# Feed-forward's first product as three f32r products, and new ticks for the steps around it

## The diff under test

The third norm (r == 2) gets the same split into `tn_hi` and `tn_lo` as the other two, and `ff1` multiplies them with a split `w1_hi`, `w1_lo` by `mm3`. The split of the weights is a new step `wf`, once for each layer, three ticks after their load. The two halves of `ff1` and `ff2` are in neighbouring ticks, and the slot of `lnbuf` is free after the split. Folded keys and values have ticks of their own, counted from the chain's start, beside the norm; the tiles begin at tick 9 of the chain. In the unit loop, `va` (the product with the values) stands before `se` (the scores' mask and maximum) in the plan. Left out below are two new buffers (`w1_hi` and `w1_lo`, 128 x 512 f32r each), an assertion, and the tables that name the step `wf`.

```diff
@@ -182,7 +182,7 @@
     def layer_norm(l, r, g):
         while ln.full() or stat.full():
             yield []
-        j, before = ln.take(*(("pe_ff1", l, g, 3) if r == 2 else ("pool_tn", l, r, g)))
+        j, before = ln.take("pool_tn", l, r, g)
         x, _ = stat.take()
         yield [("ln_a", l, r, g, x)]
         yield [("ln_b", l, r, g, x)]
@@ -190,19 +190,16 @@
         stat.done(x)
         yield [("ln_c", l, r, g, x, j, before)]
         yield []
-        if r != 2:
-            ln.done(j)
+        ln.done(j)
         yield [("ln_d", l, r, g, j)]
-        return j
-
-    def feed_forward(l, g, j):
+
+    def feed_forward(l, g):
         yield []
-        yield [("ff1", l, g, 0, j), ("ff1", l, g, 1, j)]
-        yield []
-        ln.done(j)
-        yield [("ff1", l, g, 2, j), ("ff1", l, g, 3, j)]
-        yield []
-        yield [("ff2", l, g)] + ([("ld_ff", l + 1)] if g == NG - 1 and l + 1 < NLAYER else [])
+        yield [("ff1", l, g, 0), ("ff1", l, g, 1)]
+        yield [("ff1", l, g, 2), ("ff1", l, g, 3)]
+        yield [("ff2", l, g)]
+        if g == NG - 1 and l + 1 < NLAYER:
+            back.start(ff_weights(l + 1))
 
     def first_and_second(g, j):
         while stat.full():
@@ -218,8 +215,14 @@
         for piece in "abcdef gh":
             yield [("q1_" + piece, g)] if piece != " " else []
         if g == NG - 1:
-            yield [("ld_ff", 0)]
+            back.start(ff_weights(0))
         yield from layer_norm(0, 0, g)
+
+    def ff_weights(l):
+        yield [("ld_ff", l)]
+        yield []
+        yield []
+        yield [("wf", l)]
 
...
-    def folded(l, g):
+    def idle(ticks):
+        for _ in range(ticks):
+            yield []
+
+    def folded(l, g, cm0, cm1, vt0, vt1):
+
+        yield from idle(cm0)
         yield from hold("C")
-        for half in range(2):
-            yield [("cm", l, g, half)]
+        yield [("cm", l, g, 0)]
+        yield from idle(cm1 - cm0 - 1)
+        yield [("cm", l, g, 1)]
+        ready.add((l, g))
+        yield from idle(vt0 - cm1 - 1)
+        yield from hold("Vp")
+        yield [("vt", l, g, 0)]
+        yield from idle(vt1 - vt0 - 1)
+        yield [("vt", l, g, 1)]
+
+    def tiles_from(start, l, g, gap):
+        yield from idle(start)
+        while (l, g) not in ready:
             yield []
+        yield from tiles(l, g, gap)
 
     def cross(l, g, gap):
-        if l >= 0:
-            yield from beside(layer_norm(l, 1, g), joined([[]], folded(l, g)))
-        else:
+        if l < 0:
             yield from hold("C")
             yield [("ck", g)]
             yield []
-        yield from hold("Vp")
-        yield [("vt", l, g, 0)]
-        yield []
-        yield [("vt", l, g, 1)]
-        if (l, g) == (NLAYER - 1, NG - 1):
+            yield from hold("Vp")
+            yield [("vt", l, g, 0)]
+            yield []
+            yield [("vt", l, g, 1)]
+            hj = yield from tiles(l, g, gap)
+        elif (l, g) == (NLAYER - 1, NG - 1):
+            yield from beside(layer_norm(l, 1, g), folded(l, g, 1, 3, 5, 7))
             yield from last_tiles()
         else:
-            hj = yield from tiles(l, g, gap)
+            yield from beside(beside(layer_norm(l, 1, g), folded(l, g, 1, 3, 6, 8)), tiles_from(9, l, g, gap))
         if l < 0:
             yield from first_and_second(g, hj[0])
             return
-        j = yield from layer_norm(l, 2, g)
-        yield from feed_forward(l, g, j)
+        yield from layer_norm(l, 2, g)
+        yield from feed_forward(l, g)
         if l + 1 < NLAYER:
             yield from layer_norm(l + 1, 0, g)
         else:
@@ -450,10 +471,12 @@
             add("sc", l, u)
             add("sc", l, u + 1)
             add("ex", l, u)
+        if k >= 4:
+            add("va", *where(k - 4)[::2])
+        if more:
             add("se", l, u)
             add("se", l, u + 1)
         if k >= 4:
-            add("va", *where(k - 4)[::2])
             add("vo", *where(k - 4)[::2])
         if k == 0:
             back.start(cross(-1, 2, 3))
...
@@ -1012,17 +1038,19 @@
                                        start=True, stop=True)
                 mm.then_inc(up("pe_gh", l, what, half), 1)
 
-            def ff1(l, g, c, j):
+            def ff1(l, g, c):
                 ps, before = banks.take("ff1", l, g, c, free=("act_ff1", l, g, c))
                 on.wait_ge(*at(*before))
-                on.wait_ge(*at("ld_w12", l))
-                on.wait_ge(*at("act_ln", l, 2, g))
-                m = pe.matmul(ps[:, :], w1[:, 128 * c:128 * c + 128], lnbuf[:, j, :], start=True, stop=True)
+                on.wait_ge(*at("pool_wf", l))
+                on.wait_ge(*at("pool_tn", l, 2, g))
+                s, c1 = tok(g), slice(128 * c, 128 * c + 128)
+                m = mm3(ps[:, :], (w1_hi[:, c1], w1_lo[:, c1]), (tn_hi[:, s], tn_lo[:, s]))
                 m.then_inc(up("pe_ff1", l, g, c), 1)
 
             def ff2(l, g):
                 ps, before = banks.take("ff2", l, g, free=("dve_ff", l, g))
                 on.wait_ge(*at(*before))
+                on.wait_ge(*at("ld_w12", l))
                 for a in range(GT):
                     for c in range(4):
                         on.wait_ge(*at("act_ff1", l, g, c))
@@ -1203,9 +1231,8 @@
                 buf = lnbuf[:, j, :]
                 on.wait_ge(*at("pe_ln", l, r, g))
                 act.activation(buf, banks.at("ln", l, r, g)[:, :], ACT.Identity, bias=bias, scale=scale).then_inc(up("act_ln", l, r, g), 1)
-                if r != 2:
-                    on.wait_ge(*at("act_ln", l, r, g))
-                    act.copy(tn_hi[:, tok(g)], buf).then_inc(up("act_tn", l, r, g), 1)
+                on.wait_ge(*at("act_ln", l, r, g))
+                act.copy(tn_hi[:, tok(g)], buf).then_inc(up("act_tn", l, r, g), 1)
 
             def q1_a(g):
                 on.wait_ge(*at("pe_qt", g))
@@ -1259,7 +1286,11 @@
                 on.wait_ge(*at("pe_gh", l, what, half))
                 act.copy(dst, banks.at("gh", l, what, half)[:, :]).then_inc(up("act_gh", l, what, half), 1)
 
-            def ff1(l, g, c, j):
+            def wf(l):
+                on.wait_ge(*at("ld_w12", l))
+                act.copy(w1_hi[:, :], w1).then_inc(up("act_wf", l), 1)
+
+            def ff1(l, g, c):
                 on.wait_ge(*at("pe_ff1", l, g, c))
                 b = FFB + 4 * l + c
                 a = act.activation(hT[:, c, :], banks.at("ff1", l, g, c)[:, :], ACT.Relu, bias=cols[:, b:b + 1], scale=1.0)
@@ -1740,10 +1771,13 @@
                 pool.tensor_tensor(tv, tv, lrows[:, r, :].unsqueeze(1).to_broadcast([128, GT, DM]), ALU.add).then_inc(up("pool_ln", l, r, g), 1)
 
             def ln_d(l, r, g, j):
-                if r != 2:
-                    s = tok(g)
-                    on.wait_ge(*at("act_tn", l, r, g))
-                    pool.tensor_tensor(tn_lo[:, s], lnbuf[:, j, :], f(tn_hi[:, s]), ALU.subtract).then_inc(up("pool_tn", l, r, g), 1)
+                s = tok(g)
+                on.wait_ge(*at("act_tn", l, r, g))
+                pool.tensor_tensor(tn_lo[:, s], lnbuf[:, j, :], f(tn_hi[:, s]), ALU.subtract).then_inc(up("pool_tn", l, r, g), 1)
+
+            def wf(l):
+                on.wait_ge(*at("act_wf", l))
+                pool.tensor_tensor(w1_lo[:, :], w1, f(w1_hi[:, :]), ALU.subtract).then_inc(up("pool_wf", l), 1)
 
             def h_c(g, x, j):
                 h3 = lnbuf[:, j, :].rearrange("p (n d) -> p n d", n=GT)
```

More of the change, by code:

```diff
@@ L172, in schedule @@
     ln, stat = Slots(2), Slots(3)
-    held = set()
+    held, ready = set(), set()
     def add(*step):
@@ L497, in schedule @@
         assert place["co", l, g, GT - 1] < place["vt", l2, g2, 0]
+        assert place["vt", l, g, 1] < place["co", l, g, 0]
         if g == NG - 1:
@@ L533, in decoder_kernel @@
         w12 = sb("w12", [128, 1024])
+        w1_hi = sb("w1_hi", [128, FF], F32R)
+        w1_lo = sb("w1_lo", [128, FF], F32R)
         stage = sb("stage", [128, 2048])
@@ L1283, in scalar @@
                       wv=wv, vt=vt, ce=ce, ct=ct, ln_b=ln_b, h_b=h_b, lb_g=lb_g, ln_d=ln_d, q1_a=q1_a, q1_b=q1_b, q1_d=q1_d,
-                      q1_f=q1_f, qe=qe, v=v, ex=ex, te=te, vo=vo, gh=gh, ff1=ff1, lb_a=lb_a, lb_b=lb_b, lb_c=lb_c)
+                      q1_f=q1_f, qe=qe, v=v, ex=ex, te=te, vo=vo, gh=gh, wf=wf, ff1=ff1, lb_a=lb_a, lb_b=lb_b, lb_c=lb_c)
             for step, *where in plan:
@@ L1771, in nm @@
                     pool.tensor_tensor(P4[:, a, :, :], P4[:, a, :, :], r, ALU.mult).then_inc(up("pool_nm", l, u, a), 1)
-            do = dict(begin=begin, ln_n=ln_n, h_b=h_b, lb_g=lb_g, eg_a=eg_a, wm=wm, ck=ck, sw=sw, wv=wv, sm_a=sm_a, cd=cd, cn=cn, ln_c=ln_c, ln_d=ln_d, h_c=h_c,
+            do = dict(begin=begin, ln_n=ln_n, h_b=h_b, lb_g=lb_g, eg_a=eg_a, wm=wm, ck=ck, sw=sw, wv=wv, sm_a=sm_a, cd=cd, cn=cn, ln_c=ln_c, ln_d=ln_d, wf=wf, h_c=h_c,
                       h_d=h_d, q1_b=q1_b, nm=nm)
```

## What the kernel has to compute

```python
def step(t, p):
    skv, sq, sow, sob, ckv, cq, cow, cob, w1, b1, w2, b2, pg, pb = p
    tn = _ln(t, norm_g, norm_b)
    t = _mha(tn, tn, skv, sq, sow, sob, tgt_mask) + t      # 256 keys
    tn = _ln(t, norm_g, norm_b)
    t = _mha(src, tn, ckv, cq, cow, cob, src_mask) + t     # 64 keys, the context
    tn = _ln(t, pg, pb)
    t = t + (jax.nn.relu(tn @ w1 + b1) @ w2 + b2)          # 128 -> 512 -> 128
    return (t, None)
out, _ = jax.lax.scan(step, tgt, stacked)                  # six layers
```

## The kernel as it stood

| | us |
|---|---|
| median of 3 runs (lowest, highest) | 2638.18 (2636.53, 2638.45) |
| the profiled execution's own time | 2637.99 |
| its span in the profile | 2635.2 |
| TensorE busy (PE) | 2513.2 (95%) |
| TensorE weight load busy (PEld) | 2012.7 (76%) |
| VectorE busy (DVE) | 2202.2 (84%) |
| ScalarE busy (ACT) | 1923.3 (73%) |
| GpSimd busy (POOL) | 1503.4 (57%) |
| PE waiting for the norm's rows (DVE, L1498), 18 times | 18.1 |
| PE waiting for Vp to be copied out (DVE, L1409), 22 times | 14.1 |

### Its profile

One profiled execution on the slowest core, in us unless ns is written; L12 is line 12 of the kernel. 1 busy time (PEld: TensorE's weight loads), 2 busy tenths in 40 slices (PEclk: granted clock), 3 DMA queues, 4 the chain that ended last, 5 costly groups with the idle time before them and its releaser, 6 DMA issues.

```text
span 2635.2 us, 55307 instructions
## 1 busy us (share of the span) xinstructions
PE 2513.2 (95%) x20284; PEld 2012.7 (76%) x20284; DVE 2202.2 (84%) x6466; ACT 1923.3 (73%) x5162; POOL 1503.4 (57%) x1573
## 2 busy tenths in 40 slices
PE   7689999999999999999999999999999999999986
PEld 4477777788787788787788787788787788787764
DVE  6798887888888888888888888888888888888875
ACT  4367777887787887787787777787777787776752
POOL 4565565665565665565665565665565665565542
PEclk9799999999999999999999999999999999999998
DMA  3000000000000000000000000000000000000000
GB/s 105 9 13 25 9 18 1 13 22 10 10 18 1 14 22 9 10 19 1 13 22 9 10 19 1 13 22 9 10 18 1 14 22 17 10 1 1 5 5 8
DMA packets 20891, 37.31 MB, mean 14 GB/s; under 512 B 2256, under 2 KB 9296, under 8 KB 20624
## 3 DMA queue, kind: packets, MB, share of 16 engines
q1 hardware_dynamic: 20624, 33.79, 4.1%
HBM read 32.74 MB, written 1.05 MB: 13 GB/s over the span
## 4 chain that ended last, share of the span: by engine, by line
PE 70%; DVE 22%; ACT 3%; POOL 3%; issue 2%; DMA 0%; SPq 0%; POOLq 0%
PE ps L982 10%; PE ps L963 10%; PE ps L951 9%; PE ps L852 6%; PE ps L688 5%; PE ps L690 5%; PE ps L689 5%; DVE lnbuf L1498 5%; PE ps L996 5%; DVE work L1582 4%; PE ps L837 3%; PE ps L1029 3%; PE ps L1020 3%; DVE qk_lo L1561 2%; DVE pt L1592 2%
## 5 line engine op out<-in xcount | busy, mean ns | idle before, releaser
L1771 POOL TENSOR_TENSOR work<-work,rden 128x512 f32<-128x512 f32 x768 | 784.0, 1043 | 195.3 <-DVE rden L1588 195.1
L1244 ACT ACTIVATE work<-work,nmx 128x256 f32<-128x256 f32 x1536 | 761.7, 499 | 165.7 <-DVE nmx L1582 165.5
L1582 DVE CUSTOM_DVE_ANT_0 work<-ps,maskb,rowscale 128x256 f32<-128x256 f32 x1536 | 635.2, 480 | 37.5 <-PE ps L951 36.7
L1707 POOL TENSOR_TENSOR cwork<-cwork,cmx 128x1024 f32<-128x1024 f32 x95 | 180.8, 1903 | 468.3 <-DVE cmx L1427 468.3
L963 PE MATMUL ps<-ident,work 128*128 128x128 f32 x3072 | 403.9, 277 | 12.4 <-DVE nmx L1582 5.4
L963 PEld LDWEIGHTS ps<-ident,work 128*128 128x128 f32 x3072 | 343.5, 141 | 93.9 <-issue 66.6
L982 PE MATMUL ps<-pt,V 128*64 128x256 f32 x3072 | 374.1, 385 | 0.7 <-DVE qk_lo L1561 0.5
L1712 POOL TENSOR_TENSOR cwork<-cwork,crec 128x1024 f32<-128x1024 f32 x109 | 207.5, 1904 | 247.0 <-DVE crec L1441 246.9
L1230 ACT CAST qk_hi<-ps 128x512 fp32r<-128x512 f32 x384 | 219.1, 589 | 128.0 <-PE ps L690 115.3
L1592 DVE COPY pt<-ps 128x512 f32<-128x512 f32 x384 | 258.1, 678 | 51.5 <-PE ps L963 44.8
L1244 ACT ACTIVATION_READ_ACCUMULATOR work<-work,nmx 128x1 f32 x1536 | 291.1, 189 | 0.0
(11 more groups left out here) (219 smaller groups left out, 5108.5 us busy)
## 6 DMA issues: line engine op xcount, KB each, us to landing
wo<-in_wo SPq DMA_DIRECT2D x12, 256.0 KB, 2.8
stage<-in_cqT SPq DMA_DIRECT2D x6, 512.0 KB, 3.5
stage<-in_co SPq DMA_DIRECT2D x6, 512.0 KB, 3.6
w<-in_w SPq DMA_DIRECT2D x12, 256.0 KB, 3.0
stage<-in_wv SPq DMA_DIRECT2D x5, 512.0 KB, 5.6
stage<-in_wq SPq DMA_DIRECT2D x10, 256.0 KB, 3.6
stage<-in_wk SPq DMA_DIRECT2D x10, 256.0 KB, 3.3
G<-in_mask SPq DMA_DIRECT2D x8, 256.0 KB, 2.7
```

The costliest lines, as they stand in the source:

```text
L1244: e = act.activation(P4[:, a, h, :], P4[:, a, h, :], ACT.Exp, bias=nmx[:, x, c:c + 1], scale=-1.0, accum_out=den[:, x, c:c + 1])
L1582: k = dve.tensor_tensor_reduce(P4[:, a, h, :], ps[:, 256 * a:256 * a + 256], maskb[:, n, :], rowscale[:, n:n + 1], BIG, ALU.add, ALU.min, ...
L1771: pool.tensor_tensor(P4[:, a, :, :], P4[:, a, :, :], r, ALU.mult).then_inc(up("pool_nm", l, u, a), 1)
```

## A guess before measuring

TensorE was taken to bound the loop, busy 395.30 of 400 us. From 2638 us, 10.6 us saved by the products and 1 us added for bunched ticks and load gave 2628.5 us, range 2619 to 2637 us.

## Measured

Run time went down by 0.63%.

The changed kernel takes 2622.85 us (median of 6 runs, 2618.51 to 2623.37) beside 2638.31 us for the kernel before in the same measurement: a ratio of 0.9937, interval 0.9927 to 0.9947.

The account below looks back on a forecast made before the run.

Parts of the forecast that it names:

- 48 pairs x 0.22 us = 10.6 us from the products, which arrive nearly whole: First product of 24 feed-forwards: each f32 pair of 1.72 us becomes 1.50 us in f32r, saving 10.6 us, nearly all kept.
- The folded parts keep their ticks but in the last chain, so these should bring little: Folded keys at ticks 1 and 3, values at 6 and 8, a tick earlier in the last chain: little gain, no figure.
- The bunched ticks may leave VectorE late, 1 us off: Feed-forward halves and second product in three ticks running may delay VectorE for the next scores; with added load, 1 us lost.
- Casts and subtractions are free in the loop, and the last feed-forward pays 1.9 us and saves 1.5: Split work before the first product, 1.9 us: a free tick mostly covers it; the last feed-forward pays, regaining about 1.5 us.
- a price of changing over: The longer first slot of an f32r run, included in the 1.50 us for two trios of f32r products.

## Looking back

### Why the time was in the range, and the sum behind it was not

**The outcome.** The prediction was 2628.5 us (2619 to 2637) and faster; 2622.85 us was measured. The main cause of the gain is the schedule: the feed-forward is two ticks shorter, so that the next norm stands where TensorE finds its rows ready, and the folded keys and values have new ticks that keep this gain in the last chain. With all the new ticks and the old f32 products the kernel took 2627.04 us (0.9963 of before), and with the products alone at the old ticks it took 2640.92 us (1.0015). The split products add a part only on top of the ticks: 4.2 us by the medians, 6.9 us by the ratios (0.9963 and 0.9937), and 4.5 us in three layers in the middle of the loop. That the time fell in the range was luck: the products brought less than the 10.6 us that they were to bring, and the ticks, which were to cost 1 us, brought some 10.

**"48 pairs x 0.22 us = 10.6 us from the products, which arrive nearly whole": the step that failed.** The price was somewhat low; start to start a feed-forward's first product went from 3.53 to 2.94 us, 0.59 us where 0.44 was forecast; the second of its two f32 pairs held TensorE 1.81 us, not 1.72. Its way to the end was wrong. With the products alone, three layers in the middle of the loop gained 1.1 us of the 7.3 us saved, because the scores behind the second pair grew by 6.9 us: they waited for `qk_lo`, the low part of queries and keys, which comes by GpSimd, ScalarE and VectorE. Counted from the first scores of the group it was complete after 60.34 us with either kind of product, but the scores now started after 58.48 instead of 59.19 us. The pair had been filling that latency. With the new ticks the pair stands elsewhere, and more arrives: in three layers the products save 6.1 us and the transposes around them 1.9, and the second product loses 3.4. Two feed-forwards of the 24, not one, lie behind the loop. A busy share of 395.30 us in 400 us of the loop said that TensorE seldom stood still, not that each of its instructions could shrink without making a gap behind it. The Trainium skill, in "Perfetto Trace Analysis", section "Identifying the Most-Contended Engine", says that the matmul busy share is not a good measure of how close TensorE is to roofline. No run here measures that distance; what 98.8% busy hid here is the wait behind one instruction.

**"The folded parts keep their ticks but in the last chain, so these should bring little": failed.** It holds in the middle layers, which take 1189.7 us with the new ticks of the folded keys and values alone, as before. It overlooks the decoder's first chain, whose folded values and tiles come four ticks earlier; TensorE waits 3.3 us there for the low part of the norm. And in the drained end the last chain meets the steps of the last block (`last_block`) of the group before it. Beside the shorter feed-forward the old folded ticks make the end, from the last scores on, 11.9 us longer (127.6 against 115.7 us), and the kernel 11 us slower (2634.12 against 2622.85 us): TensorE waits once 6.3 us for `hT`, VectorE's result in that block. Beside the old feed-forward the new ones cost 8 us over the whole kernel (2645.46 us).

**"The bunched ticks may leave VectorE late, 1 us off": wrong in its sign.** They are the largest gain. A feed-forward two ticks shorter puts the next layer's norm two ticks earlier, where TensorE does not arrive before VectorE's rows: 1.42 + 2.00 us for the transposes and the scores behind them became 0.44 + 1.62 us, in three of four groups. With f32 products this alone shortened three layers by 11.1 us and brought the last scores 16.4 us forward, but the end took 16 us back until the folded parts moved too. Putting the norm back by two idle ticks in the changed kernel took 14 of the 15.6 us of three layers away, apart from a stretch of low clock, and the kernel took 2644.81 us. The price of bunching is in the second product, 3.57 to 3.94 us in each feed-forward: TensorE waits inside it for the third and fourth part's ReLU. It needs the cheaper products too: with f32 products at the same ticks the second product takes 3.66 us and no such wait stands in it.

**"Casts and subtractions are free in the loop, and the last feed-forward pays 1.9 us and saves 1.5": right in the middle layers, wrong at the first feed-forward, and helped by the clock at the last.** The groups cost 0.62 and 1.28 us each as said, and in the middle layers no product waits for the low part. But the first feed-forward of the decoder waits 1.79 us for it, and 4.56 us with the products alone. In the last feed-forward TensorE comes from the norm's transposes to the second product in 8.59 us before (2605.62 to 2614.21 us) and 8.56 us after (2588.46 to 2597.02 us), with the wait for the low part in the open. The first product comes 1.99 us later behind the transposes and takes 6.48 us before and 4.46 us after, 2.02 us less. That saving is one of low clock: the granted clock was 0.54 and 0.61 in the two. The forecast's 1.5 us had no working behind it; its own price, 0.22 us a pair, gives 0.44, and the 0.59 us of the loop would have left 1.4 us of the wait unpaid (an estimate). Before:

```profile
2605.62 1.24 PE L864 MATMUL ps<-ident,lnbuf 128*128 128x128 f32 x4 [5.36 <-DVE lnbuf L1498]
2607.73 6.64 PE L1020 MATMUL ps<-lnbuf,w 128*128 128x512 f32 x8 [0.87 <-ACT lnbuf L1205]
2614.21 4.11 PE L1029 MATMUL ps<-w,hT 128*128 128x128 f32 x32
```

After:

```profile
2588.46 1.15 PE L890 MATMUL ps<-ident,lnbuf 128*128 128x128 f32 x4 [5.11 <-DVE lnbuf L1529]
2592.56 0.76 PE L714 MATMUL ps<-tn_hi,w_hi 128*128 128x512 f32 x1 [2.95 <-POOL tn_lo L1776]
...
2597.02 4.11 PE L1057 MATMUL ps<-w,hT 128*128 128x128 f32 x32
```

**What the gain of the loop loses elsewhere.** At the scores of group 2 of the last layer the change is 23.8 us ahead (2332.41 against 2308.65 us), at the end of the span 17.1 us. Some 3.4 us go between there and the last scores, and 3.3 us in the end. The first part goes with the feed-forward's ticks, which move the last block's steps too: that stretch takes 190.4 us before and 193.8 us in the change, 193.1 us with the feed-forward's ticks alone in f32, and 189.4 us when the changed kernel's norm and last block are put back by two ticks. The granted clock does not explain it, with 0.98 before and 0.99 in the change. The second part was not settled; the granted clock in the end is 0.89 before and 0.85 in the change, and the stretches of low clock lie differently in every trace there. At the first scores of all the change is 1.4 us ahead (110.19 against 111.55 us), by no step of its own, since the plans are the same up to there. At those of group 3 in layer 0 it is 1.1 us behind (448.46 against 447.40 us). The two waits for the low part of the norm, 3.3 us at the first tiles and 1.8 us at the first feed-forward, lie in between; how much of the loss is theirs was not separated.

### What to carry to other kernels

In a loop whose engines hand work around in a fixed order, an instruction on the busiest engine may also be the cover for a latency that others set; before its saving is booked, look at which wait stands next behind it in the queue and what sets that wait's end. A shift of a step by one or two ticks can be worth more than a cheaper step, so a change that does both is to be tried with each part alone, and the drained head and end counted apart from the loop. A part that loses alone (here the folded ticks by 8 us, the products by 4 us) can be what makes another part pay.

### What the runs showed of the hardware

An f32 product of 512 columns holds TensorE 0.86 us (1.72 us for two), an f32r one 0.23 us from start to start, so that three f32r products take 0.69 us. The Trainium skill, "FP8 and Floating Point Precision", section "TensorE Precision Notes", has true FP32 take four passes through the array; the ratio of the two products in the trace, 3.7, comes near to four.

The first f32r product behind f32 work shows 0.32 us instead of 0.23. The forecast took that for a price of changing over. But the eight transposes ahead of it show 0.79 us (1188.43 to 1189.22 us in the changed kernel), where eight ahead of f32 work show 0.87 (1196.92 to 1197.79 us before). The two differences, 0.09 and 0.08 us, nearly cancel, so that the change of kind costs next to nothing, and a pair of the first product with the transposes ahead of it went from 0.87 + 1.72 = 2.59 us to 0.79 + 1.47 = 2.26 us.
